# RWKV time mix in a perceiver layer: the recurrence as a sum over lags instead of eight scans over a state

**Trace summary.** The page is one execution under the profiler, slowest core; times in us unless marked ns, Lnnn a source line. Parts: engine busy times, 40 slices in busy tenths (PEclk is TensorE's granted clock), DMA queues, the critical chain, the costliest instruction groups (busy, mean ns, idle before and its releaser), DMA issues. The chain is left out here.

```text
span 627.6 us, 14494 instructions
## 1 busy us (share of the span) xinstructions
PE 517.2 (82%) x4330; PEld 348.2 (55%) x4330; DVE 408.9 (65%) x784; ACT 344.4 (55%) x1022; POOL 382.2 (61%) x720
## 2 busy tenths in 40 slices
PE   3899999999999999836888689897528559999890
PEld 2567777777777777622222233233216349998780
DVE  7468788787877878593393782868464925554436
ACT  3678888888888888411422614325325226564430
POOL 4136666666666666417479495695347457777760
PEclk9979999999999999976798897899858669999996
DMA  9215563222222221000000000000001002111217
GB/s 214 54 56 166 170 168 85 79 70 75 75 73 77 67 77 48 11 1 0 0 1 1 0 2 0 1 0 1 0 17 52 0 20 54 51 56 51 51 52 201
DMA packets 57639, 34.15 MB, mean 54 GB/s; under 512 B 4298, under 2 KB 56356, under 8 KB 57604
## 3 DMA queue, kind: packets, MB, share of 16 engines
q1 hardware_dynamic: 55108, 28.60, 16.3%
q0 software_dynamic: 2496, 5.12, 3.0%
HBM read 29.05 MB, written 4.65 MB: 54 GB/s over the span
## 5 line engine op out<-in xcount | busy, mean ns | idle before, releaser
L571 ACT ACTIVATE probs<-psum,neg_max 128x289 f32<-128x289 f32 x256 | 125.8, 498 | 35.3 <-DVE neg_max L744 35.3
L744 DVE TENSOR_REDUCE neg_max<-psum 128x1 f32<-128x289 f32 (+1 forms) x192 | 95.4, 552 | 46.7 <-PE psum L677 46.7
L627 PE MATMUL psum<-ident,probs 128*128 128x128 f32 x512 | 83.7, 287 | 1.6 <-ACT probs L571 1.3
L627 PEld LDWEIGHTS psum<-ident,probs 128*128 128x128 f32 x512 | 60.0, 153 | 27.1 <-issue 25.1
L919 POOL TENSOR_TENSOR read<-recep,state 128x496 f32<-128x496 f32 x32 | 44.7, 1398 | 30.2 <-DVE state L1155 30.2
L462 POOL TENSOR_TENSOR inv_spread<-quad_of,inv_sum 128x128 f32<-128x128 f32 x64 | 25.5, 399 | 56.7 <-DVE inv_sum L740 56.7
L677 PE MATMUL psum<-kT,q_heads 32*128 32x289 f32 x512 | 50.4, 463 | 0.6 <-ACT probs L571 0.6
L571 ACT ACTIVATION_READ_ACCUMULATOR probs<-psum,neg_max 128x1 f32 x256 | 50.4, 197 | 0.0
L1155 DVE TENSOR_TENSOR_SCAN state<-decay,kv 128x512 f32<-128x512 f32 x32 | 49.2, 1537 | 1.1
L1400 POOL DMA_INDIRECT y_rows<-x_sq,dest_row x39 | 38.4, 984 | 11.9 <-issue 9.5
L1084 PE MATMUL psum<-read,to_column 128*128 128x512 f32 x64 | 37.5, 670 | 9.4 <-POOL read L919 9.4
(11 more groups left out here) (263 smaller groups left out, 1265.0 us busy)
## 6 DMA issues: line engine op xcount, KB each, us to landing
k_in<-in_ctx SPq DMA_DIRECT2D x64, 128.0 KB, 2.5
v_in<-in_ctx SPq DMA_DIRECT2D x64, 128.0 KB, 2.5
w_gate<-in_L_ffn_Wg SPq DMA_DIRECT2D x1, 1408.0 KB, 7.5
w_up<-in_L_ffn_Wu SPq DMA_DIRECT2D x1, 1408.0 KB, 7.3
x_res<-in_x SPq DMA_DIRECT2D x4, 256.0 KB, 3.8
v_own<-in_ctx SPq DMA_DIRECT2D x2, 512.0 KB, 7.8
w_down<-in_L_ffn_Wd SPq DMA_DIRECT2D x2, 512.0 KB, 5.5
x_rows<-x_cen SPq DMA_DIRECT2D x4, 256.0 KB, 2.3
```

Source lines behind the costliest of these rows:

```text
L571: last = nc.scalar.activation(probs_of(par, gr), bank[S_BANK[gr]][:, 0:KEYS], ACT.Exp, bias=neg_max[:, par, gr:gr + 1], accum_out=row_sum[ ...
L627: last = pe.transpose(bank[PT_BANK[h]][:, P * (2 * k + c):P * (2 * k + c) + P], probs_of(par, 2 * h + k)[:, P * c:P * c + P], ident[:])
L744: nc.vector.tensor_reduce(neg_max[:, par, start:end], psum[:, start:end, 0:KEYS], AX.X, ALU.max, negate=True).then_inc(s_max, 1)
```

**Starting point.**

| | before |
|---|---|
| median of 3 runs | 634.21 us (624.92 to 634.62) |
| the profiled execution's own time | 629.33 us |
| its span in the profile | 627.6 us |
| granted TensorE clock, mean | 0.901 of full speed |
| PE busy | 517.2 us (82%) |
| PEld busy | 348.2 us (55%) |
| DVE (VectorE) busy | 408.9 us (65%) |
| ACT (ScalarE) busy | 344.4 us (55%) |
| POOL (GpSimd) busy | 382.2 us (61%) |

**Task.**

```python
def step(S, inp):
    r_t, k_t, v_t, d_t = inp
    kv = k_t[..., :, None] * v_t[..., None, :]
    y = jnp.einsum('bhi,bhij->bhj', r_t, S + u[None, :, :, None] * kv)
    return (d_t[..., None] * S + kv, y)
S0 = jnp.zeros((Bq, H, N, N), x.dtype)          # N = 8 channels of a head here
_, ys = jax.lax.scan(step, S0, (rT, kT, vT, dT))
y = ys.transpose(1, 0, 2, 3).reshape(Bq, Tq, Cq)
... # group norm over each head, times gate g, times Wo
```

**Modification.** The state is no longer formed. The output at token t is written as a sum over the lag, t - s: for each lag VectorE multiplies the receptance, decayed over the tokens between, by the key `lag` tokens earlier (`pair`); TensorE sums it over the head's channels (`same_head`); VectorE multiplies the sum by the value `lag` tokens earlier (`part`); TensorE adds that to Y. The decayed receptance is carried from lag to lag by one VectorE product more (`decayed`). The diff goes through all lags of the 32-token sequence, 0 (the bonus) to 31, and a lag works on 16 x (32 - lag) columns. GpSimd leaves the recurrence: its products `read`, the split of the value and the building of `spread_value` and `to_column` go. Receptance and key are projected first in a block, value and decay after them, and the mixing follows that order.

```diff
--- before.py
+++ after.py
@@ -783,14 +783,9 @@
...
-            LAG = 2
+            RING = 3
...
-            bonus_in = tile("bonus_in", [P, BLK])
-            bonus = tile("bonus", [P, 2, BLK])
-            kv = tile("kv", [P, 2, BLK])
-            state = tile("state", [P, LAG + 1, BLK])
-            read = tile("read", [P, LAG + 1, BLK])
-
-            value, y_cen, y_sq, y_rstd = [x_sq[:, TPB * k:TPB * k + TPB, :].rearrange("p t c -> p (t c)") for k in range(4)]
+            value = tile("value", [P, 2, BLK])
+            decayed = tile("decayed", [P, RING, BLK])
+            pair = tile("pair", [P, RING, BLK])
+            part = tile("part", [P, RING, BLK])
+
+            y_cen, y_sq, y_rstd = [x_sq[:, TPB * k:TPB * k + TPB, :].rearrange("p t c -> p (t c)") for k in range(3)]
...
+            MIX_ORDER = (1, 3, 2, 0, 4)
+
+            def mix_no(n, f):
+                return 5 * n + MIX_ORDER.index(f)
+
             def mixing(n):
-                return [("hidden", n)] + [("mix", n, f) for f in range(5)]
+                return [("hidden", n)] + [("mix", n, f) for f in MIX_ORDER]
+
+            def lag_no(n, lag):
+                return N * n + lag
 
             order = [("shift", 0)] + mixing(0)
             for n in range(NB):
-                order.append(("project", n, "v"))
+                order += [("project", n, "r"), ("project", n, "k")]
                 if n:
-                    order.append(("y", n - 1, D - 2))
-                order.append(("project", n, "decay1"))
+                    order += [("part", n - 1, N - 1), ("y", n - 1, N - 2)]
+                order += [("project", n, "v"), ("pair", n, 0)]
                 if n:
-                    order += [("y", n - 1, D - 1), ("centre", n - 1)]
-                order += [("project", n, k) for k in ("r", "k", "decay2", "g")]
-                order.append(("bonus_in", n))
-                for j in range(D):
-                    order.append(("state", n, j))
-                    if j == 1 and n + 1 < NB:
-                        order.append(("shift", n + 1))
-                    if j >= LAG:
-                        order.append(("y", n, j - LAG))
+                    order += [("y", n - 1, N - 1), ("centre", n - 1)]
+                order += [("project", n, "decay1"), ("pair", n, 1), ("part", n, 0), ("project", n, "decay2"), ("project", n, "g")]
+                for lag in range(2, N):
+                    order += [("pair", n, lag), ("part", n, lag - 1), ("y", n, lag - 2)]
                     if n:
-                        order += [(name, n - 1) for name, when in (("variance", 0), ("norm", 2), ("gated", 3), ("output", 5))
-                                  if j == when]
-                    if j == 1:
-                        order.append(("bonus", n))
-                    if j == 4:
-                        order.append(("add_bonus", n))
-                    if j >= 2 and n + 1 < NB:
-                        order.append(mixing(n + 1)[j - 2])
-            order += [("y", NB - 1, D - 2), ("y", NB - 1, D - 1)]
+                        order += [(name, n - 1) for name, when in (("variance", 2), ("norm", 4), ("gated", 5), ("output", 7))
+                                  if lag == when]
+                    if n + 1 < NB:
+                        if lag == 3:
+                            order.append(("shift", n + 1))
+                        if lag in (5, 7, 8, 10, 11, 13):
+                            order.append(mixing(n + 1)[(5, 7, 8, 10, 11, 13).index(lag)])
+            order += [("part", NB - 1, N - 1), ("y", NB - 1, N - 2), ("y", NB - 1, N - 1)]
             order += [(name, NB - 1) for name in ("centre", "variance", "norm", "gated", "output")]
+
+            split_at = {("pair", q // 5, 3 * (q % 5) + 1): q for q in range(len(splits))}
...
-                    elif s == ("project", n, "v"):
-                        pool.wait_ge(s_value, n + 1)
-                        if n:
-                            pool.wait_ge(s_prod, prod_no[("state", n - 1, D - 1)] + 1)
-                        g.tensor_tensor(value_low[:], value[:], value_high[:].bitcast(F32), ALU.subtract).then_inc(s_value_low, 1)
-                    elif s == ("project", n, "decay2"):
-
-                        pool.wait_ge(s_decay, n + 1)
-                        g.memset(decay[:, par].rearrange(SEQ, n=N)[:, :, 0:1], 0.0).then_inc(s_decay_cut, 1)
-                    elif s[0] == "state":
-                        q = D * n + s[2]
-                        pool.wait_ge(s_state, q + 1)
-                        pool.wait_ge(s_recep, n + 1)
-                        if q > LAG:
-                            pool.wait_ge(s_y, q - LAG)
-                        g.tensor_tensor(read[:, q % (LAG + 1)].rearrange(SEQ, n=N)[:, :, 1:N],
-                                        recep[:, par].rearrange(SEQ, n=N)[:, :, 1:N],
-                                        state[:, q % (LAG + 1)].rearrange(SEQ, n=N)[:, :, 0:N - 1], ALU.mult).then_inc(s_read, 1)
...
                         elif s[2] == "v":
-                            if n:
-                                act.wait_ge(s_bonus, n)
-                                act.wait_ge(s_value_low, n)
-                                act.wait_ge(s_prod, prod_no[("state", n - 1, D - 1)] + 1)
-                            nc.scalar.copy(value_high[:], source)
-                            nc.scalar.copy(value[:], source).then_inc(s_value, 1)
+                            if n >= 2:
+                                act.wait_ge(s_part, lag_no(n - 1, 0))
+                            nc.scalar.copy(value[:, par], source).then_inc(s_value, 1)
...
-                    elif s[0] == "bonus":
-                        pe.wait_ge(s_bonus_in, n + 1)
-                        product(s, same_head[:], bonus_in[:])
-                    elif s[0] == "state":
-                        pe.wait_ge(s_spread_value, 1)
-                        pe.wait_ge(s_value_low, n + 1)
+                    elif s[0] == "pair":
+                        lag = s[2]
+                        pe.wait_ge(s_pair, lag_no(n, lag) + 1)
                         bank_free(s)
-                        pe.matmul(prod_bank(s), spread_value[:, s[2], :], value_high[:], start=True, stop=False)
-                        pe.matmul(prod_bank(s), spread_value[:, s[2], :], value_low[:], start=False, stop=True).then_inc(s_prod, 1)
+                        some = SPB * (N - lag)
+                        pe.matmul(prod_bank(s)[:, 0:some], same_head[:], pair[:, lag_no(n, lag) % RING, 0:some],
+                                  start=True, stop=True).then_inc(s_prod, 1)
                     elif s[0] == "y":
-                        j = s[2]
-                        q = D * n + j
-                        pe.wait_ge(s_tocolumn, 1)
-                        pe.wait_ge(s_read, q + 1)
-                        if j == 0 and n:
-                            pe.wait_ge(s_y_sq, n)
-                        pe.matmul(Y, to_column[:, j, :], read[:, q % (LAG + 1)], start=(j == 0), stop=(j == D - 1)).then_inc(s_y, 1)
-                    elif s[0] == "add_bonus":
-                        pe.wait_ge(s_bonus, n + 1)
-                        pe.matmul(Y, centre[:], bonus[:, par], start=False, stop=False)
+                        lag = s[2]
+                        if lag == 0:
+                            pe.wait_ge(s_centre, 1)
+                            if n:
+                                pe.wait_ge(s_y_sq, n)
+                        pe.wait_ge(s_part, lag_no(n, lag) + 1)
+                        pe.matmul(Y.rearrange(SEQ, n=N)[:, :, lag:N], centre[:],
+                                  part[:, lag_no(n, lag) % RING, 0:SPB * (N - lag)].rearrange(SEQ, n=N - lag),
+                                  start=(lag == 0), stop=(lag == N - 1)).then_inc(s_y, 1)
...
-                    elif s[0] == "bonus_in":
-                        v.wait_ge(s_recep, n + 1)
-                        v.wait_ge(s_key, n + 1)
-                        if n:
-                            v.wait_ge(s_bonus, n)
-                        nc.vector.scalar_tensor_tensor(bonus_in[:], recep[:, par], params[:, PAR_BONUS:PAR_BONUS + 1],
-                                                       key[:, par], ALU.mult, ALU.mult).then_inc(s_bonus_in, 1)
-                    elif s[0] == "bonus":
-                        v.wait_ge(s_prod, prod_no[("bonus", n)] + 1)
+                    elif s[0] == "pair":
+                        lag = s[2]
+                        if lag == 0:
+                            v.wait_ge(s_recep, n + 1)
+                            v.wait_ge(s_key, n + 1)
+                        elif lag >= 2:
+                            v.wait_ge(s_decayed, (N - 2) * n + lag - 1)
+                        q = lag_no(n, lag)
+                        if q >= RING:
+                            v.wait_ge(s_prod, prod_no[("pair", (q - RING) // N, (q - RING) % N)] + 1)
+                        out_ = pair[:, q % RING, 0:SPB * (N - lag)].rearrange(SEQ, n=N - lag)
```

(122 more changed lines are left out.)

12 lines of the change are left out of this document (1 added, 11 removed).

**Predicted.** The prediction took no single engine as full in the recurrence, a scan step being handed round TensorE, VectorE and GpSimd. It summed 634 + 83 (VectorE) - 15 (idle) - 4 (setup) + 6 (round trips) = 704 us, range 678 to 736.

**Effect.** Change in run time: +20.4%.

| | before | after |
|---|---|---|
| median | 625.69 us (622.01 to 634.62, 10 runs) | 751.35 us (748.29 to 755.32, 10 runs) |
| the profiled execution, its span | 629.33 us, 627.6 us | 751.4 us, 749.7 us |
| PE, DVE busy in the span | 517.2, 408.9 us | 621.8, 488.6 us |
| ACT, POOL busy in the span | 344.4, 382.2 us | 343.3, 321.3 us |

The changed kernel takes 1.204 times as long (95% interval 1.200 to 1.208), 126 us more. Four of the ten executions of the kernel before took 634 us, a slower state that the ratio leaves out, so it lies a little above 751.35 / 625.69 = 1.201. In the two profiled spans the recurrence, from VectorE's first operation of block 0 to the next stage's first `ln_sum`, grew from 152.6 to 276.6 us. What lies before it took 307.9 and 306.6 us, what lies behind it 167.1 and 166.6 us, so the whole difference is inside.

The account below looks back on a forecast made before the run.

Parts of the forecast that it names:

- VectorE's work: In the recurrence: 77 us of scans, products and bonus removed, 160 us of narrow products added, 83 us more.
- The cost of 0.15 us plus 1.05 us per 1000 columns: Price of one VectorE product in the recurrence, making about 40 us a block, 160 us in all.
- The rival named with the forecast: VectorE's narrow products cost about 120 us, idle time absorbs 43, ending near 634 us; chance within 2% 0.04.
- I let idle time absorb 15 us of the 83: In the recurrence, VectorE's 52 us of idle time was to take up 15 us of its 83 us added work.
- The block's turn: Idle time there (8.46 us before `bonus_in`) shrinks as receptance and key come first; `decayed` soon waits for decay.
- TensorE as a second load that can't hide: Lag products add some 60 us over four blocks to TensorE, 80% busy; it sets the pace in long early lags.
- the forecast's 6 us for round trips: In the short late lags, round trips between the engines add about 6 us.
- GpSimd's dropped setup, 4 us: GpSimd's setup for the recurrence goes, counted as 4 us saved.

**Why the prediction was wrong.**

The direction was right, slower by more than 2%, but the forecast of 704 us (678 to 736) was too low: the kernel takes 751.35 us. The chip makes it 126 us slower, the forecast had 70. The forecast started from 634 us, 8 us above the median of the ten runs before, so the change itself was missed by 56 us and not by 47.

- **VectorE's work: right, in part by luck.** The forecast set 160 us of narrow products against 77 us of scans and bonus, 83 us more. In the recurrence VectorE's busy time went from 99.0 to 178.0 us, 79.0 more. The cost of 0.15 us plus 1.05 us per 1000 columns held down to the narrowest where GpSimd was idle: 0.18 us for 16 columns, 0.69 us for 512. Added up one by one, though, the new products took 176 us. The forecast left out GpSimd's hold on VectorE: with GpSimd's work moved to ScalarE in shortened form the products took 162 us, VectorE's busy time fell by 13.3 us and the kernel took 738.57 us. The other way went an overlap: VectorE operations back to back overlap by some 0.08 us in the records (a `mix_part` from 418.02 lasts 0.75 us, the next `pair` starts at 418.69), which busy time counts once. The two misses nearly cancel. The rival named with the forecast, narrow products at 120 us in all, did not come true.
- **The step that failed: "I let idle time absorb 15 us of the 83".** VectorE's idle time in the recurrence didn't shrink by 15 us, it grew by 45.0, from 53.6 to 98.6. Issuing each mixing product one lag earlier on TensorE, with all work kept, brought the kernel from 751.35 to 716.15 us and VectorE's wait before `mix_part`, the next block's mixing, from 36.6 to 0.7 us. Even so its idle time was 66.5 us, 13 more than before the change: the 15 us were not absorbed there either. The forecast added up the work of each engine; it didn't read the new list of steps for who stands behind whom. The mixing product had come to stand behind two fp32 lag products on TensorE, and VectorE's next `pair`, on which TensorE waits, behind `mix_part`. Had the forecast let idle time absorb nothing, it would have said 634 + 83 - 4 + 6 = 719 us; the rest of the miss is mostly idle time that the change made.
- **The block's turn: right, but worth nothing.** The wait for key and receptance was to shrink because they come first, and a wait for the decay was to follow. It went from 27.5 to 11.0 us, and the decay's wait took 15.7: together 26.7 us, so no idle time was freed here.
- **TensorE as a second load that can't hide: right in kind, too small, and not in the sum.** The forecast had some 60 us more work for TensorE and gave it no term. Its busy time in the recurrence grew by 105.6 us (119.6 to 225.2). The lag products, priced at 31 us a block or 124 in all by scaling a 512-column product down, took 103.9 + 94.2 = 198 us. That price gives 0.62 us for a product of 336 columns; it took 0.83 us at full clock and 1.49 us at the lower level (1.2 GHz). With the mixing order mended, taking 46.8 us of `decayed` work from VectorE brought 21 us only, cheap bf16 lag products alone 2 us, and both cuts together 43 us: 716.15 to 673.39 us. In the narrow late lags the forecast's 6 us for round trips was hardly needed: in the last 26 us of lags VectorE was busy for 23.46, and of its idle time 1.68 us was one wait for `x_res`.
- **GpSimd's dropped setup, 4 us: not shown.** The recurrence began 1.4 us earlier, and among edited kernels, whose steps before it are nearly the same, the start lay anywhere from 304.4 to 306.1 us.

**The main cause of the measured outcome:** the lag form gives VectorE 79 us more work in the recurrence (178.0 against 99.0 us), and none of it went into VectorE's idle time, which grew by 45 us as well; together they are the 124 us by which the recurrence grew. Of the kernel's 126 us, 35 went when the one mixing product was issued a lag earlier (751.35 to 716.15 us): in the new order VectorE and TensorE take turns at the mixing of the next block. These 35 us hold a share of the clock, whose mean in the recurrence rose from 0.84 to 0.93 with that edit, and the kernel before waited 6.3 us at this place too. With the order mended the recurrence still took 90 us more than before the change: 77 us more VectorE work (176.3 against 99.0) and 13 us more idle time. Cutting both engines' lag work, with the `decayed` products left out and bf16 operands on TensorE, brought 43 us of that (to 673.39 us); VectorE's cut alone brought 21, TensorE's alone 2. About 50 us over the kernel before were still left. In the profiled execution they are half VectorE's work (125.4 against 99.0 us) and half idle time (79.9 against 53.6 us); how much of this idle time is owed to a clock of 0.63 was not settled.

**What to carry to other kernels.**

When a change alters a shared list of steps, walk each engine's queue for one turn of the loop: an operation that an engine needs early costs all that stands ahead of it on the engine that makes it, and here issuing the product one step ahead of its use brought 35 us for a few lines. Don't count idle time as room for new work before knowing which wait makes it; waits for another engine can come back, and grow, as the 53.6 us here did to 98.6. Give every engine whose work grows a term in the sum, priced from the widths and clock level that it will run at. Where two engines hand every small step to each other, cutting the work of one shows little until the other is cut too (21 and 2 us alone, 43 us together).

**What the runs showed of the hardware that was not expected.**

VectorE's products with both inputs in SBUF took over twice their time when they started while a GpSimd operation was running (304 columns: 1.12 against 0.47 us), which made 13.3 us over the recurrence. Those with one input in PSUM took the same with GpSimd at work and with it quiet (54.8 and 54.9 us in all). And less work on TensorE lowered its granted clock: with bf16 lag products it was 0.60 in the recurrence against 0.84, and with them on top of the mended order 0.62 against 0.93, so that TensorE's busy time there fell to 152.7 us only, from 202.6. In each pair the two kernels differ only in the operands of the lag products; by what step the clock falls was not tested.
